# Attention's first pass: key fill moved behind the split parts, stores of the first parts ahead of a wait; mixing stage: five steps of the next sequence's preparation moved in the issue order

### What does this kernel compute?

```python
x = L0_attn_x                                  # (8, 512, 256)
xn = layernorm(x)
x = x + attention(xn, Wq, Wk, Wv) + experts(xn, gate_w, w1, w2)
#   attention: 16 heads of 16 channels, rotary q and k, softmax(q k^T / 4) v
#   experts:   each token goes to its best of 16 experts, at most 320 tokens an expert
xn = layernorm(x)
x = x + mamba(xn, ...) + mx_linear(xn, weight, bias)
#   mamba:     x, z = in_proj(xn); u = silu(conv(x)); delta = softplus(...)
#              h_t = exp(delta_t A) h_(t-1) + delta_t B_t u_t;  y_t = C_t h_t + D u_t
#              out_proj(y * silu(z));  512 channels with 16 states each
#   mx_linear: blocks of 32 rounded to an FP6 grid with a scale each, times the weight
return x
```

### What does the change do?

In the attention block the stores of the first parts (side 0) of the first pass are issued ahead of the wait for the scatters and the loads of the first experts' rows. GpSimd's fill of `k_st` moves from between its other fills to behind them, and waits until VectorE has made both sides' parts. `nil` and `ident16` are now made without a drain between them.

In the mixing stage `weigh` goes from -11 to -15, `statistics` from -8 to -11, `add` from -6 to -8, `root` from -1 to -5 and `input` from 25 to 26. No computation is added or taken away.

```diff
-ACT_AT = {"weigh": -11, "normalise": -3, ...
+ACT_AT = {"weigh": -15, "normalise": -3, ...
-DVE_AT = {"max": 0, "statistics": -8}
-POOL_AT = {"gather": -16, "add": -6, "root": -1, "down": 7, "up": 10, "input": 25}
+DVE_AT = {"max": 0, "statistics": -11}
+POOL_AT = {"gather": -16, "add": -8, "root": -5, "down": 7, "up": 10, "input": 26}
...
                         for part in range(3):
                             for u in (2 * side, 2 * side + 1):
                                 sp.dma_start(io["parts"][part, u].rearrange("d h t -> h d t"), parts[:, part, u, :]).then_inc(parts_stored, 16)
+                        if first and side == 0:
+                            sp.wait_ge(sb["scattered"], NT * 16)
+                            for i in range(2):
+                                load_rows(i, i)
...
-                sp.wait_ge(sb["scattered"], NT * 16)
-                for i in range(2):
-                    load_rows(i, i)
                 sequence(0, True, True)
...
-                nc.gpsimd.memset(k_st[STACK:P, :, :], -1.0)
+                nc.gpsimd.memset(nil[:, :, :], 0.0)
+                nc.gpsimd.tensor_copy(ident16[:, :], sb["ident"][:, :])
                 pool.drain()
-                nc.gpsimd.memset(nil[:, :, :], 0.0)
-                pool.drain()
-                nc.gpsimd.tensor_copy(ident16[:, :], sb["ident"][:, :]).then_inc(set_up, 1)
+                pool.wait_ge(parts_ready, 2)
+                nc.gpsimd.memset(k_st[STACK:P, :, :], -1.0).then_inc(set_up, 1)
```

More of the change, by code:

```diff
@@ L75 @@
 PE_AT = {"turn_x": (-2, -2), "x": (0, 2, 4, 6), "turn_quant": (9, 9), "bc": 12, "dt": (14, 14, 16, 16), "z": (23, 24, 26, 27)}
-ACT_AT = {"weigh": -11, "normalise": -3, "turned": (0, 0), "x": (4, 6, 8, 10), "round": 5, "silu_u": 11, "quant": (12, 12), "rows": 14,
+ACT_AT = {"weigh": -15, "normalise": -3, "turned": (0, 0), "x": (4, 6, 8, 10), "round": 5, "silu_u": 11, "quant": (12, 12), "rows": 14,
           "dt": (16, 16, 18, 18), "softplus": 20, "z": (26, 27, 29, 30), "silu_z": 31}
-DVE_AT = {"max": 0, "statistics": -8}
-POOL_AT = {"gather": -16, "add": -6, "root": -1, "down": 7, "up": 10, "input": 25}
+DVE_AT = {"max": 0, "statistics": -11}
+POOL_AT = {"gather": -16, "add": -8, "root": -5, "down": 7, "up": 10, "input": 26}
 OUT_PROJ, OUT_COPY = (18, 19, 20, 21), (22, 24)
```

### What does the profiler show before the change?

How to read it: one execution, slowest core, us unless ns; L and a number is a source line. 1 busy time by engine, 2 the same in 40 slices (tenths; PEclk the granted TensorE clock), 3 DMA queues, 4 the chain that set the end, 5 groups by cost and what they waited for, 6 DMA issues and landing times. The chain is left out here.

```text
span 2026.9 us, 22043 instructions
## 1 busy us (share of the span) xinstructions
PE 1669.0 (82%) x6616; PEld 747.4 (37%) x6616; DVE 1511.9 (75%) x2254; ACT 998.1 (49%) x1524; POOL 892.4 (44%) x662
## 2 busy tenths in 40 slices
PE   7388999999999999999987678687886869878465
PEld 7252534536253443526233123233332323323032
DVE  6446474564646466454658999999999999999998
ACT  3115435252533435253565756656575665657542
POOL 2710000000000000000349787978788887877863
PEclk9988989899898989999879677898877788887666
DMA  5573451536364351626234232433424233341520
GB/s 192 197 117 106 78 147 43 89 108 104 105 93 131 58 121 66 105 98 107 88 110 168 104 116 95 129 118 119 145 84 157 95 125 109 119 147 54 166 94 11
DMA packets 103331, 223.83 MB, mean 110 GB/s; under 512 B 12913, under 2 KB 65266, under 8 KB 99554
## 3 DMA queue, kind: packets, MB, share of 16 engines
q1 hardware_dynamic: 100194, 214.70, 38.2%
q0 software_dynamic: 3072, 8.37, 1.3%
HBM read 169.57 MB, written 53.48 MB: 110 GB/s over the span
## 5 line engine op out<-in xcount | busy, mean ns | idle before, releaser
L1325 POOL TENSOR_TENSOR work<-rep,bc 128x1024 f32<-128x1024 f32 x256 | 596.4, 2355 | 152.8 <-PE ps L1657 144.3
L1554 DVE TENSOR_TENSOR_SCAN ps<-ps,work 128x512 f32<-128x512 f32 x512 | 624.0, 1219 | 14.1 <-POOL work L1325 8.3
L1447 ACT ACTIVATE ps<-rep,a_neg 128x512 f32<-128x512 f32 x512 | 344.9, 688 | 294.2 <-DVE work L1560 292.2
L832 DVE TENSOR_REDUCE m<-ps 128x1 f32<-128x512 f32 x512 | 328.1, 685 | 164.0 <-PE ps L967 160.4
L719 ACT ACTIVATE prob<-ps 128x1024 f32<-128x1024 f32 x256 | 257.5, 1021 | 233.2 <-PE ps L991 231.4
L1560 DVE TENSOR_TENSOR work<-ps,bc 128x512 f32<-128x512 f32 x512 | 344.2, 672 | 0.0
L637 POOL TENSOR_TENSOR m_parts<-m,nil 128x16 bf16<-128x16 f32 x32 | 7.0, 220 | 590.0 <-DVE m L832 590.0
L1632 PE MATMUL ps<-xn_sb,front_w 128*128 128x512 f32 (+1 forms) x448 | 214.4, 632 | 33.3 <-ACT xn_sb L1381 33.3
L1657 PE MATMUL ps<-work,pick 128*32 128x512 f32 x1024 | 163.5, 717 | 83.5 <-DVE work L1560 83.5
L967 PE MATMUL ps<-k_st,q_st 96*128 96x512 bf16 x512 | 202.3, 439 | 35.6 <-DVE m L832 25.4
L991 PE MATMUL ps<-q_st,k_st 99*128 99x512 bf16 x512 | 166.5, 423 | 0.9 <-DVE e_rest L808 0.4
(11 more groups left out here) (206 smaller groups left out, 2004.2 us busy)
## 6 DMA issues: line engine op xcount, KB each, us to landing
rep<-rep_rows SPq DMA_DIRECT2D x128, 512.0 KB, 6.3
front_w<-in_w SPq DMA_DIRECT2D x32, 1024.0 KB, 8.5
bc<-bc_rows SPq DMA_DIRECT2D x32, 512.0 KB, 4.7
rep_rows<-inputs SPq DMA_DIRECT2D x32, 512.0 KB, 5.4
qk_parts<-parts SPq DMA_DIRECT2D x96, 128.0 KB
q_st<-qk_parts SPq DMA_DIRECT2D x96, 128.0 KB, 10.1
k_st<-qk_parts SPq DMA_DIRECT2D x96, 128.0 KB, 11.5
dispatch<-zeros SPq DMA_DIRECT2D x4, 1280.0 KB, 10.6
```

What stands on the lines that cost most here:

```text
L832: nc.vector.tensor_reduce(m[:, g % 2, qt, 2 * pair + i:2 * pair + i + 1], ps[:, S0 + i, :], AX.X, ALU.max).then_inc(s_reduced, 1)
L1325: nc.gpsimd.tensor_tensor(work[:, n % WS, :, :], rep[:, g % RS, 2 * h:2 * h + 2, 1, :], bc[:, k, 0, :].unsqueeze(1).broadcast_to([P, 2, SE ...
L1447: nc.scalar.activation(state(m), rep[:, g % RS, 2 * h + i, 0, :], ACT.Exp, scale=a_neg[:, c, 2 * h + i, k:k + 1]).then_inc(decay_ready, 1)
L1554: nc.vector.tensor_tensor_scan(state(m), state(m), work[:, n % WS, i, :], 0.0, ALU.mult, ALU.add).then_inc(state_ready, 1)
```

### How long did it take before?

| | |
|---|---|
| time, median of 3 runs | 2026.22 us (2023.09 to 2027.42) |
| profiled execution: its own time, span | 2028.68 us, 2026.9 us |
| busy share: PE, DVE, ACT, POOL | 82%, 75%, 49%, 44% |
| 70 to 134 us (first pass up to the first scores), 64 us | PE busy 41.97, DVE 24.54, ACT 11.17, POOL 30.82 |
| 1355 to 1480 us (mixing stage, steady), 125 us | PE busy 97.28, DVE 121.53, ACT 79.97, POOL 101.25 |
| same stretch, granted TensorE clock | 0.82 |

### What was predicted before the run?

The first pass was taken as bound by the chain from VectorE's parts through store and stacked load, the mixing stage by VectorE; 4 + 8 + 1 = 13 us gave 2013 us, range 2007 to 2023.

### Did it help?

The kernel needs nearly the same time, 0.44% less.

| | before | changed |
|---|---|---|
| median | 2026.16 us (6 runs, 2023.09 to 2027.69) | 2017.69 us (6 runs, 2017.29 to 2018.87) |
| ratio, 95% interval | | 0.9956 [0.9946, 0.9966] |
| profiled execution: span | 2026.9 us | 2016.1 us |
| first scan to last scan (starts) | 1075.6 to 2014.7: 939.1 us | 1074.0 to 2004.2: 930.2 us |
| first scores of the first pass | 133.28 us | 133.59 us |

The change made the kernel 8.5 us faster. The mixing stage alone is 8.9 us shorter. The first scores of the first attention pass come no sooner.

A forecast was written before the change was run, and what follows sets the result against it.

The forecast's parts named there:

- Attention, 4 us forecast: First attention pass: moving the key-stack fill behind VectorE's parts readies them about 5.8 us sooner; TensorE's 4.05 us wait is won.
- Waits for the added rows, 8 us forecast: Mixing stage: VectorE's five 2.2 us waits for GpSimd's add shrink to about 1 us each, gaining 6 to 11, say 8.
- Root, 1 us forecast: Mixing stage: the earlier root ends ScalarE's waits before normalising, which reach VectorE as at most 5.8 us; counted as 1.

### Why was the prediction right in direction and range, and which of its terms were off?

The forecast was 2013 us (2007 to 2023) from 2026 us: 4 us in attention's first pass, 8 us from VectorE's waits for the added expert rows whose statistics it takes, 1 us from the earlier root. Measured: 2017.69 us, 8.5 us less.

In what follows a decay is what ScalarE makes for a scan and a drive what GpSimd makes for it. The root is GpSimd's reciprocal root, which ScalarE needs for the normalising of the next sequence.

**The main cause.** The gain lies in the mixing stage. VectorE's waits for the added rows fell there from 11.0 to 4.1 us and its waits for decays from 5.8 us to none, and the other moves gain nothing while GpSimd's root stays in its old place. With the five offsets changed and attention left alone the kernel took 2016.72 us against 2025.55 us. With statistics, add and weighing moved but root and inputs left it took 2025.31 us against 2026.11 us, no measurable gain. With the root alone put back in the changed kernel it took 2034.75 us, 17 us more than the changed kernel. In the kernel before, the last root began at 1777.64 us behind three drives, and ScalarE had stood 3.24 us for it:

```profile
1770.70 6.97 POOL L1325 TENSOR_TENSOR work<-rep,bc 128x1024 f32<-128x1024 f32 x3
1777.64 0.20 POOL L1286 TENSOR_TENSOR front_rstd<-front_moments,front_eps 128x4 f32<-128x4 f32 x1
...
1779.64 2.07 ACT L1376 ACTIVATE xn_sb<-xn_sb,front_shift,front_rstd 128x256 f32<-128x256 f32 x4 [3.24 <-POOL front_shift L1291]
```

In the changed kernel the root begins 11.7 us ahead of the normalising, which no longer waits:

```profile
1754.50 0.20 POOL L1287 TENSOR_TENSOR front_rstd<-front_moments,front_eps 128x4 f32<-128x4 f32 x1
...
1766.16 2.06 ACT L1377 ACTIVATE xn_sb<-xn_sb,front_shift,front_rstd 128x256 f32<-128x256 f32 x4
```

ScalarE's 19.7 us of such waits are gone, and with them VectorE's 5.8 us of waits for decays, which ScalarE makes from the same queue. How much of this is the root's own move and how much that of the inputs by one piece was not separated: no run had the early root with the inputs in their old place, and none the early root with the statistics in theirs. With the root in its old place, the later inputs do harm: from first to last scan the mixing stage took 945.8 us with them and 937.5 us without.

**Attention, 4 us forecast: the step that failed.** It took the 6.54 us of the keys' cast, which ran beside GpSimd's fill of the key stack, for a cost of every execution. In two other profiles of the old attention code the cast began just ahead of the fill and took 0.69 us, and the first scores came at 130.18 and 129.81 us without the change, against 133.28 us in the profile that the forecast was read from. The step also held that TensorE's expert matmuls would end at 129.2 us either way. In the changed kernel they ended only as the first scores began, at 133.59 us. The stores of side 0, issued while the last scatters were under way, raised the scatters' median landing from 3.2 to 4.7 us, and the experts' rows were loaded at 102.91 instead of 99.19 us. With the fill moved but the stores left, the rows were loaded at 99.39 us. The Trainium skill, "DMA: Bandwidth & Descriptors", section "Issuing engines are not separate DMA queues", says that transfers started by different engines run on the same 16 DMA engines and interleave; the trace agrees, with 3.2 and 4.7 us. In the median the attention part is worth nothing that the runs can tell: against the kernel before, the ratio is 0.9956 with both parts of the change, 0.9952 with the mixing part alone, and 1.0003 [0.9993, 1.0013] with the fill moved alone.

One reason why the fill moved alone did not show in the median is that the old code often has its first scores as soon. A second may be that the rest of the first pass varies by more than what was to be won. From its first scores to those of the second pass it took 113.7 to 113.8 us in four of the eight profiles and 116.4 to 117.1 us in the other four, and both lengths came with the old attention code and with the changed one. The kernel before, then the changed one (length, busy us of PE, PEld, DVE, ACT, POOL, then the granted TensorE clock):

```profile
133.28:250.34 117.06, 109.40 (x500) 51.67 (x501) 63.91 (x113) 47.41 (x78) 6.80 (x18) 0.93 0.43 93
```

```profile
133.59:247.33 113.74, 106.12 (x502) 50.69 (x500) 63.84 (x113) 47.78 (x80) 6.80 (x18) 0.95 0.41 92
```

TensorE is busy 3.3 us longer in the long pass. Its clock was granted at the lower level, 1.2 GHz, for 17.1 us of the pass in the four long ones and for 10.2 us in the four short ones; why it differs is open.

**Waits for the added rows, 8 us forecast.** These waits behaved nearly as forecast: 1 us was to stay of each of five, and 4.1 us stayed in all of 11.0 us, so that 6.9 us went, 1.1 us less than forecast. But a removed wait is only worth what the next one does not take back. With these three steps moved alone, VectorE's waits for decays rose by 3.6 us, and the stage from first to last scan went only from 939.1 to 937.5 us.

**Root, 1 us forecast.** This term was mis-sized. I read its worth off VectorE's 5.8 us of waits for decays and discounted it, without asking what the earlier statistics do if the root stays. All 5.8 us went, and with the early root (and the inputs one piece later) the mixing stage reaches its 8.9 us.

**What was not foreseen.** VectorE's small scaling of the block maxima rose from 3.0 to 8.4 us in seven, because the shifted queues now let it begin while a GpSimd drive runs. The changed kernel's seventh:

```profile
1783.29 2.37 POOL L1326 TENSOR_TENSOR work<-rep,bc 128x1024 f32<-128x1024 f32 x1
...
1784.54 1.16 DVE L1536 TENSOR_SCALAR front_absmax<-front_absmax 128x32 f32<-128x32 f32 x1
```

It ends at 1785.70 us, the drive at 1785.66 us. In the kernel before, six of the seven lie in gaps between drives and take 0.18 us. VectorE's busy time in the stage rose by 3.7 us in all: 5.4 us more for the scaling, 1.7 us less for the rest. That the scaling takes this from the gain is worked out from busy and idle time and was not shown by a run that frees it.

That the stage's 8.9 us came so near the 9 us forecast for it is luck: 6.9 us of one wait and 5.8 us of the other went where 8 and 1 us were forecast, and a busy time that nobody forecast took 3.7 us back. What is left of the miss, 13 us forecast against 8.5 us, is about the 4 us of attention.

### What carries over to other kernels?

A collision in one profile is one execution: before pricing it, look at how close the two starts are (here the cast began 0.93 us after the fill in one profile and 0.18 us ahead of it in another) and at a second profile. When steps of one chain are moved, price the whole chain; pulling in an early step only moves the wait to the next step that stays. A gain of 3 or 4 us is also no more than what one pass varies by here. And a store brought forward in a queue can be paid for by transfers of another queue that something else waits for.

### What did the runs show of the hardware?

A short VectorE operation was held to the end of the GpSimd operation that ran when it began: the 128x32 scaling took 0.18 us in a gap and up to 2.3 us when GpSimd ran a drive, which reads two tensors. With constants as operands and with a second tensor in place of one it took 1.2 us on average alike. VectorE's reduction of 128x1024 ahead of it, which has one input, also ran inside drives and kept its 1.2 us. During GpSimd's fill of the key stack, which only writes, VectorE's two-tensor subtraction took its usual 1.22 us, whereas a cast that began 0.93 us after the fill took 6.54 us instead of 0.69 us. Where the cast began 0.18 us ahead, it took its 0.69 us and the fill 7.38 instead of 6.92 us. The Trainium skill, "SBUF — State Buffer", section "Who interferes with whom", has the rule: casts and `tensor_scalar` can take the port pair shared with GpSimd for their whole length, whoever comes second waits, and an operation with two inputs in SBUF contends with a GpSimd operation that reads but not with one that only writes. These runs agree: the scaling was held in both forms beside the reading drive (1.2 us), the subtraction was not held beside the writing fill (1.22 us), and of cast and fill the one that came second waited. By the same rule the form with a second tensor could not have freed the scaling.
